# Attention with a network on its scores: another table of where the small pieces of matmul work go

### What does this kernel compute?

```python
xn = layernorm(x)                                        # x: 8 x 512 x 128
q, k, v = heads(xn @ w_qkv)                              # 16 heads of 64
q, k = apply_rope(q), apply_rope(k)                      # x * cos + rotate_half(x) * sin
scores = einsum('bhid,bhjd->bhij', q, k) / sqrt(64)
kerple = -softplus(log_p) * log1p(softplus(log_a) * |i - j|)
hdn = gelu(concat([scores, kerple], heads) @ w1 + b1)    # 32 -> 32, at every (i, j)
refined = hdn @ w2 + b2                                  # 32 -> 16
weights = softmax(causal(scores + kerple + refined))
out = x + (weights @ v) @ w_o + experts(xn)              # 16 experts, top 2
```

### What was edited?

`PLAN` is replaced. Starred pieces, by block: from 6 to 7 in block 0, from 4 to 8 in block 1, from 5 to 4 in block 2 and from 2 to 4 in block 3. `ROTATE_AT` and `ROPE_AT` move by up to two steps, and the store and load of the first half's inverse sums are issued in step 6 and not 7. Everything else is as it was.

```diff
@@ -44,46 +44,46 @@
 ROW_GROUPS = P // PE_ROWS
 QK = (0, 2, 1, 3)
 GAPS = 2
-ROTATE_AT = (5, 4, 6, 4)
-ROPE_AT = (5, 4, 6, 6)
+ROTATE_AT = (4, 5, 4, 5)
+ROPE_AT = (6, 6, 5, 6)
 SUMS_AT = (6, 2)
-R_STORE_AT = (7, 3)
-R_LOAD_AT = (7, 3)
+R_STORE_AT = (6, 3)
+R_LOAD_AT = (6, 3)
 Y_AT = 7
 N_PAIRS = (2, 4, 8, 8)
 PLAN = (
-    (("sc:0", "sc:1* sc:2* pv0"),
-     ("", "sc:3"),
-     ("t1:0 t1:1", ""),
-     ("r1", "t1:2* t1:3 t1:4"),
-     ("", "t1:5 t1:6* qk:0 qk:2 qk:1"),
-     ("", "t1:7 qk:3"),
-     ("pv1", "r0* v:0 v:1"),
-     ("", "t0:0 o* t0:1")),
-    (("", "sc:0 pv0* sc:1 sc:2* sc:3"),
-     ("t1:0", "sc:4"),
-     ("", "sc:5* r1 sc:6* sc:7"),
-     ("t1:1 qk:0", ""),
-     ("qk:2 qk:1", "qk:3"),
-     ("pv1 t0:0 o t0:1 t0:2", ""),
-     ("t0:3", "v:1"),
-     ("r0 v:0", "")),
-    (("sc:0", "sc:1 sc:2* pv0* sc:3"),
+    (("", "sc:0 sc:1* pv0* t1:0* sc:2"),
+     ("t1:1", ""),
+     ("sc:3", "t1:2* r1 qk:0* t1:3 t1:4"),
+     ("t1:5", "qk:2* t1:6 qk:1"),
+     ("t1:7", "qk:3* pv1 v:0"),
+     ("", "t0:0"),
+     ("", "t0:1 r0"),
+     ("", "v:1 o")),
+    (("", "sc:0 sc:1* sc:2 sc:3* pv0 v:0"),
      ("", "sc:4"),
-     ("", "sc:5"),
-     ("", "sc:6"),
-     ("r1 t1:0 t1:1", "sc:7 v:1* qk:0 t1:2"),
-     ("t1:3 qk:2", "qk:1 pv1* qk:3"),
-     ("t0:0", "o t0:1* t0:2 r0"),
-     ("t0:3 v:0 t0:4 t0:5", "")),
-    (("sc:0", "pv0 v:0 v:1* t1:0 t1:1"),
-     ("t1:2", "sc:1* t1:3 qk:0"),
-     ("t1:4", ""),
-     ("r1 qk:2", ""),
-     ("t1:5", "qk:1"),
-     ("", "pv1 t0:0 t0:1 t0:2 t0:3 qk:3 t0:4"),
-     ("t0:5 t0:6", "t0:7"),
-     ("r0", "o")),
+     ("r1", "sc:5* t1:0"),
+     ("sc:6", ""),
+     ("", "t1:1* sc:7* v:1 qk:0"),
+     ("", "pv1 qk:2 o"),
+     ("", "t0:0 r0* t0:1* t0:2* t0:3 qk:1"),
+     ("qk:3", "")),
+    (("sc:0", "sc:1* v:1 pv0 v:0* sc:2"),
+     ("t1:0", "sc:3"),
+     ("", "t1:1 sc:4* sc:5"),
+     ("", "r1 sc:6* sc:7"),
+     ("", "qk:0 t1:2"),
+     ("t1:3 qk:2", "pv1 qk:1 t0:0 qk:3 t0:1"),
+     ("", "o t0:2 r0"),
+     ("t0:3 t0:4", "t0:5")),
+    (("", "sc:0 v:1* pv0* t1:0* t1:1* sc:1"),
+     ("qk:0", "t1:2"),
+     ("", "v:0 t1:3"),
+     ("r1", "qk:2"),
+     ("", "t1:4 qk:1"),
+     ("t1:5", "pv1 t0:0 t0:1 t0:2 t0:3 t0:4 t0:5"),
+     ("r0 t0:6", "qk:3"),
+     ("t0:7", "o")),
 )
 FIRST = (("v:0", "v:1"), ("sc:0", "sc:1"), ("sc:2", "sc:3"))
 LAST = (("pv0", 0),) + tuple(("t1", u) for u in range(QB)) + (("r1", 0),) + tuple(("t1", u) for u in range(QB, 2 * QB)) + \
```

### What did one profiled run look like?

The page is one execution under the profiler, slowest core; times in us unless marked ns, Lnnn a source line. Parts: engine busy times, 40 slices in busy tenths (PEclk is TensorE's granted clock), DMA queues, the critical chain, the costliest instruction groups (busy, mean ns, idle before and its releaser), DMA issues.

```text
span 1751.2 us, 56216 instructions
## 1 busy us (share of the span) xinstructions
PE 1591.7 (91%) x23504; PEld 915.1 (52%) x23504; DVE 1146.8 (65%) x2678; ACT 1059.1 (60%) x1953; POOL 520.0 (30%) x411
## 2 busy tenths in 40 slices
PE   4798888896899999999999999999999999999988
PEld 2223333333555665566557565655665575557545
DVE  5766666654577677667766766776667667666754
ACT  2687787783455656555565556464645656555555
POOL 1000000003334324524352343234234523342341
PEclk8899999998799999999999999999999999999999
DMA  3443333343565456545644654575466446635631
GB/s 86 135 159 110 104 104 113 104 128 104 159 211 157 133 170 206 153 117 170 207 129 145 217 158 140 163 215 148 117 177 201 133 130 203 196 113 155 217 110 48
DMA packets 235362, 260.26 MB, mean 149 GB/s; under 512 B 111976, under 2 KB 183272, under 8 KB 234984
## 3 DMA queue, kind: packets, MB, share of 16 engines
q1 hardware_dynamic: 229736, 255.51, 48.1%
q10 hardware_dynamic: 5376, 1.18, 0.4%
HBM read 130.52 MB, written 92.54 MB: 127 GB/s over the span
## 4 chain that ended last, share of the span: by engine, by line
PE 56%; ACT 11%; DVE 5%; issue 2%; DMA 1%; POOL 0%; SPq 0%; DVEq 0%; ACTq 0%; POOLq 0%
PE p_up L1528 15%; PE p_gap L1443 7%; PE p_gap L1464 7%; PE p_down L1507 6%; PE p_gap L1427 5%; PE p_gap L1482 4%; ACT hid L1254 4%; ACT pr L1243 3%; ACT L1254 3%; PE p_gap L1494 3%; PE p_gap L1539 2%; PE p_up L1482 2%; PE p_up L1443 2%; DVE pT L1333 1%; DVE std L1276 1%
## 5 line engine op out<-in xcount | busy, mean ns | idle before, releaser
L1254 ACT ACTIVATE hid<-p_up,cols 128x160 f32<-128x160 f32 (+31 forms) x512 | 331.0, 698 | 468.5 <-PE p_up L1528 467.7
L1210 POOL TENSOR_TENSOR pr<-xa,ker_mask 128x32 f32<-128x32 f32 (+31 forms) x256 | 332.5, 1317 | 494.6 <-DMA xa<-s_scratch 407.3
L423 ACT ACTIVATE e_hid<-p_hid,b1c 128x1024 f32<-128x1024 f32 x256 | 269.0, 1112 | 82.4 <-PE p_hid L721 81.7
L1243 ACT ACTIVATE pr<-pr,nmx 128x80 f32<-128x80 f32 (+31 forms) x512 | 256.2, 502 | 39.3 <-DVE nmx L1358 37.9
L1333 DVE COPY pT<-p_gap 128x512 f32<-128x512 f32 x298 | 200.8, 688 | 91.4 <-PE p_gap L1464 88.5
L1358 DVE CUSTOM_DVE_ANT_0 pr<-p_down,pr 128x80 f32<-128x80 f32 (+31 forms) x512 | 200.1, 429 | 77.9 <-PE p_down L1507 69.2
L1528 PE MATMUL p_up<-ker_rows,w_up 32*64 32x16 f32 (+31 forms) x4096 | 182.2, 410 | 36.9 <-ACT hid L1254 32.4
L1464 PE MATMUL p_gap<-a_ident,pr 128*128 128x128 f32 x1192 | 186.2, 286 | 9.9 <-ACT pr L1243 3.0
L1276 DVE TENSOR_SCALAR std<-p_gap 128x512 f32<-128x512 f32 (+1 forms) x246 | 147.6, 641 | 65.8 <-PE p_gap L1443 63.6
L1464 PEld LDWEIGHTS p_gap<-a_ident,pr 128*128 128x128 f32 x1192 | 131.0, 143 | 88.7 <-issue 37.2
L1507 PE MATMUL p_down<-hid,w_down 64*32 64x16 f32 (+31 forms) x4096 | 174.4, 397 | 2.2 <-DVE nmx L1358 1.9
(11 more groups left out here) (136 smaller groups left out, 1893.9 us busy)
## 6 DMA issues: line engine op xcount, KB each, us to landing
s_scratch<-std SPq DMA_DIRECT2D x112, 512.0 KB, 3.7
gs<-gT_scratch SPq DMA_DIRECT2D x128, 256.0 KB
rot<-raw_sin SPq DMA_DIRECT2D x256, 128.0 KB, 2.9
s_scratch<-std SPq DMA_DIRECT2D x64, 384.0 KB, 2.5
rsb<-r_scratch SPq DMA_DIRECT2D x128, 128.0 KB, 3.2
xa<-s_scratch SPq DMA_DIRECT2D x8, 512.0 KB, 5.0
xa<-s_scratch SPq DMA_DIRECT2D x8, 496.0 KB, 5.6
xa<-s_scratch SPq DMA_DIRECT2D x8, 480.0 KB, 5.6
```

What stands on the lines that cost most here:

```text
L423: nc.scalar.activation(hid[:, j % AB], p_hid[:, j % HB], ACT.Gelu, bias=b1c[:, ep:ep + 1])\
L1210: nc.gpsimd.tensor_tensor(pr[:, 2 * s:2 * s + 2, w], xa[:, s % RING, :, wx], ker_mask[:, :, wx], ALU.add)\
L1243: nc.scalar.activation(pr[:, t, keys(ib, t)], pr[:, t, keys(ib, t)], ACT.Exp, scale=-1.0, bias=nmx[:, t:t + 1], accum_out=sums[:, t:t + 1] ...
L1254: nc.scalar.activation(hid[:, t // 2 % 2, two, 0:n_keys], p_up[:, two, 0:n_keys], ACT.Gelu, bias=cols[:, 3:4]).then_inc(gelu_done, 1)
```

### How fast was the old version?

| | before |
|---|---|
| median of 3 runs | 1754.13 us (1747.45 to 1757.67) |
| profiled execution | 1752.97 us, span 1751.2 us |
| TensorE matmul busy | 1591.7 us (91%) |
| VectorE, ScalarE, GpSimd busy | 1146.8, 1059.1, 520.0 us |
| chain of waits | TensorE 56%, ScalarE 11%, VectorE 5% |
| granted TensorE clock, 400 to 1740 us | 0.98 of full speed |

### What happened to the run time?

Run time went up by 2.4%.

The changed kernel takes 1791.59 us (median, 1790.34 to 1797.75) against 1751.93 us of the kernel before, both from four runs. The ratio is 1.0236, with a 95% interval of 1.021 to 1.0262: slower by 2.4%, or 39.7 us.

The account below looks back on a forecast made before the run. The prediction took TensorE to bound attention. It summed 1.3 us from the widest block and 0.2 us from the others to 1.5 us a batch, 12 us in eight, less 1 us: 1754 - 11 = 1743 us, range 1724 to 1763 us.

Parts of the forecast that it names:

- TensorE bounds attention, and the work stays the same, so only idle time can change the time: Attention: matmuls neither added nor removed; only TensorE's idle time, 7.6 us a batch and 61 us over eight, or new waits count.
- The widest block gains 1.3 us, as its waits for the gelu are filled: Widest block, 47.2 us: a value piece in step 2 and side scores moved to step 0 remove 1.3 of 2.4 us idle.
- The sum: All four blocks: 1.5 us a batch, 12 us in eight, less 1 us for the first and last block.
- The other three blocks gain 0.2 us together: Blocks 0 to 2: 0.2 us net; added idle-bank pieces avoid some gap-bank waits, the second block having nearly nothing to give.
- Side banks cost waits for VectorE's reads: Blocks 0 and 2: the next first product must wait for VectorE to read added pieces; included in the 0.2 us net.
- The strongest way to slower: Block 1: last query and key piece in step 7, rotation queued at step 6; loads and rope late, delaying block 2.
- The sums for that case, 1759 and 1778 us: Late loads and rope: 2 us a batch gives 1759 us; 3 us with no gain in the widest block, 1778 us.
- The earlier inverse store and load remove no wait on TensorE: Inverse sums' store and load: no TensorE wait removed of their own; they only make the earlier product's read safe.

### Why was the prediction wrong?

The prediction was 1743 us, 0.6% faster; 1791.6 us was measured, 2.4% slower. The main cause of the loss is one load on SyncE's queue. The new table puts the scores piece `sc:1` of the widest block at the end of step 0 and `qk:0`, a piece of queries and keys, at the front of step 1. The load of the transposed rows `xT`, which `qk:0` needs, is issued behind the stores of step 0's scores, so it went out only when `qk:0` was already next on TensorE. TensorE waited 3.7 us for it on average in seven batches and in six of them ran at the lower clock behind it, for some 6 us in the one looked at closely. With only that load issued ahead of the stores, the changed kernel took 1756.5 us: the loss fell from 39.7 to 6.5 us. With the load left in its place and `sc:1` moved behind it, the wait was gone as well (1771.4 us, as that move brought two waits of 1.0 us a batch). With only this block's new table in the kernel before, it took 1783.1 us; with only this block's table put back in the changed kernel, 1758.9 us.

- *TensorE bounds attention, and the work stays the same, so only idle time can change the time.* Half right. The matmuls are the same 23504, and the loss began as idle time. But the work got dearer too: at the lower clock `qk:0` took 2.08 and not 1.16 us. The slowed blocks took 51.2 to 53.5 us, against 49.9 us of the one whose clock stayed up.
- *The widest block gains 1.3 us, as its waits for the gelu are filled.* This is the step that failed. It filled the gaps on the engines' rows and didn't follow the load that the moved piece needs: its place in SyncE's queue and 3.8 us to land. The block went from 47.7 to 52.0 us. The sum put this load at nothing. Even with the load early the block gains only 0.3 us (47.4 us): the 1.06 us that `sc:1` had waited and the 0.65 us ahead of step 3's first product are gone, as forecast, but 0.81 us stand ahead of step 2's first product instead. Step 1's gelus start behind a table load of 1.28 us, which the sum left out. And the same pieces took more of TensorE's time: in one such block its idle time fell from 2.4 to 1.4 us, while its busy time rose from 45.3 to 45.8 us; why isn't shown.
- *The other three blocks gain 0.2 us together.* Wrong by about 1 us a batch. Block 1's usual length fell by 0.3 us, block 2's grew by 0.3 us and block 0's mean by 1.2 us. In block 0, step 5 was left with 1.0 us of work beside a table load and two gelus, and TensorE waited 1.5 us a batch behind it where before it waited 0.3. With a value piece moved there and the load early, the kernel took 1751.1 us, level with before.
- *Side banks cost waits for VectorE's reads.* Right that they exist: 17.0 us in the changed kernel in two rows that the kernel before doesn't have. But those waits are all still there in the kernel that runs level with the kernel before (11.6 and 5.3 us), so elsewhere about as much was gained. One gain is seen: the old table's side-bank scores waited 9.5 us for gelus, the new one's don't. How much of either belongs to a single starred piece wasn't isolated.
- *The strongest way to slower: the rotation queued ahead of its piece in block 1 holds back loads and the rope.* The right queue and the wrong transfer. No wait of TensorE for the rope shows, SyncE's waits for what it rotates fell from 99.7 to 74.1 us in all, and the usual lengths of blocks 1 and 2 changed by 0.3 us each. The sums for that case, 1759 and 1778 us, came from another mechanism than the one measured.
- *The earlier inverse store and load remove no wait on TensorE.* Nothing contradicts it, and it wasn't tried alone. SyncE stood longer for the inverse sums, 245 us in place of 155 us in all, and no row shows work that this made late.

### What carries over to other kernels?

A piece of work that is moved takes its inputs' transfers with it: before moving it, find where its load stands in the issuing queue, what the entries ahead of it wait for, and how long it takes to land. A queue that waits in program order turns a piece moved on another engine into a late load, so loads with nothing to wait for belong ahead of stores that wait. An idle gap on TensorE can cost more than its length, as the matmuls behind it may run at the lower clock; and the step behind a switch of ScalarE's function needs filler for the table load too.

### What did the runs show of the hardware that was not expected?

- Waits of 2.0 to 4.1 us on TensorE, in a stretch where it was otherwise busy all the time, were followed by matmuls at the lower clock in 17 of 21 cases (six of seven in the changed kernel, six of seven with `qk:0` moved two pieces later, five of seven with only block 3's new table in the kernel before). With waits of 2.2 us on average this still made blocks of 50.0 to 51.1 us out of 48.4 us.
- Shorter waits were followed by it too, less often. In the changed kernel's narrowest block, two of the seven batches behind the first had it behind waits of 0.5 and 0.7 us, and took 37.5 us in place of 36.4. The window from 619 to 621 us is in one of them (the granted clock is the third number from the end):

```profile
619.00:621.00 2.00, 2.00 (x25) 1.85 (x19) 2.00 (x7) 0.00 (x0) 0.46 (x1) 0.50 0.19 46
```

- The clock isn't a function of the wait's length alone: 3.50 us left it at full speed in one block, while 2.10 us in another was followed by a `qk:0` of 2.07 us in place of 1.16 us.
- The gelu's table load was not done while ScalarE waited for TensorE. In the narrowest block it stood 2.90 us idle, and the 1.28 us load began only when the product was there. Whether the load could be had earlier wasn't tried.
